# The router of the eight-expert block run inside the attention loop before it, and its score products taken from unsummed rotary parts

**Trace summary.** How to read it: one execution, slowest core, us unless ns; L and a number is a source line. 1 busy time by engine, 2 the same in 40 slices (tenths; PEclk the granted TensorE clock), 3 DMA queues, 4 the chain that set the end, 5 groups by cost and what they waited for, 6 DMA issues and landing times. The chain is left out here.

```text
span 1670.1 us, 32500 instructions
## 1 busy us (share of the span) xinstructions
PE 1169.8 (70%) x9338; PEld 896.7 (54%) x9338; DVE 1016.8 (61%) x3199; ACT 748.3 (45%) x1699; POOL 649.1 (39%) x621
## 2 busy tenths in 40 slices
PE   3995333078785005998998349998999987189995
PEld 2884222067664004777676215555555655178885
DVE  5777555245443344687888527888888886255662
ACT  3661111044332015777776225666656655144441
POOL 2774777647777510000000041233333433314443
PEclk9997555589998557999999669999999998589998
DMA  5112111566553530000000011111111110465550
GB/s 135 43 33 47 54 53 53 96 162 165 151 152 95 176 85 13 14 13 19 13 13 7 14 45 15 14 23 29 30 32 26 32 26 27 112 188 167 161 165 27
DMA packets 142796, 113.74 MB, mean 68 GB/s; under 512 B 31619, under 2 KB 132102, under 8 KB 142726
## 3 DMA queue, kind: packets, MB, share of 16 engines
q1 hardware_dynamic: 128134, 80.73, 19.5%
q0 software_dynamic: 14592, 32.17, 5.6%
HBM read 68.83 MB, written 39.82 MB: 65 GB/s over the span
## 5 line engine op out<-in xcount | busy, mean ns | idle before, releaser
L2282 POOL DMA_INDIRECT results_b<-tile_y,tile_index x156 | 156.0, 1000 | 71.2 <-issue 46.1
L2152 PE MATMUL bank<-tile_down,tile_hidden 128*128 128x128 f32 x1232 | 163.5, 277 | 0.2 <-issue 0.2
L2152 PEld LDWEIGHTS bank<-tile_down,tile_hidden 128*128 128x128 f32 x1232 | 158.4, 193 | 8.4 <-issue 0.3
L1578 ACT ACTIVATE d_prob<-d_prob 128x512 f32<-128x512 f32 x128 | 80.1, 626 | 153.7 <-DVE d_prob L1296 153.5
L1646 POOL MEMSET d_keys<- 128x8192 f32 x1 | 6.9, 6924 | 360.7 <-POOLq L259 360.7
L1882 POOL DMA_INDIRECT rows_b<-route_row,route_index x128 | 122.7, 959 | 49.9 <-issue 46.3
L2282 POOL DMA_INDIRECT out_dram<-tile_y,tile_index x76 | 80.5, 1059 | 135.6 <-DVE tile_y L2251 118.3
L2138 PE MATMUL bank<-tile_x_rest,tile_w_high 128*128 128x512 f32 x230 | 105.8, 460 | 16.3 <-DVE tile_x_rest L2234 11.5
L1447 PEld LDWEIGHTS bank<-ident,d_prob 128*128 128x128 f32 x512 | 55.2, 144 | 107.7 <-ACT d_prob L1578 64.7
L1447 PE MATMUL bank<-ident,d_prob 128*128 128x128 f32 x512 | 84.8, 289 | 26.7 <-ACT d_probT L1585 26.1
L2124 PE MATMUL bank<-ident,tile_rows 128*128 128x128 f32 x232 | 38.7, 292 | 84.8 <-DMA tile_rows<-rows_b 57.7
(11 more groups left out here) (305 smaller groups left out, 3216.5 us busy)
## 6 DMA issues: line engine op xcount, KB each, us to landing
tile_rows<-rows_b SPq DMA_DIRECT2D x39, 260.0 KB, 3.0
tile_rows<-rows_e SPq DMA_DIRECT2D x19, 514.0 KB, 4.1
tile_up<-L_ffn_expert_wv_dram SPq DMA_DIRECT2D x19, 512.0 KB, 3.4
combine_got<-results_b SPq DMA_DIRECT2D x16, 512.0 KB, 4.7
tile_up<-L_ffn_W_dram SPq DMA_DIRECT2D x39, 128.0 KB
tile_down<-L_ffn_W_dram SPq DMA_DIRECT2D x39, 128.0 KB, 2.4
tile_down<-L_ffn_expert_proj_dram SPq DMA_DIRECT2D x19, 256.0 KB, 2.8
x_rows<-x_dram SPq DMA_DIRECT2D x8, 512.0 KB, 7.2
```

Source lines behind the costliest of these rows:

```text
L1578: nc.scalar.activation(prob[:, n % 4, :], prob[:, n % 4, :], ACT.Exp, scale=SCALE).then_inc(powered.sem, 1)
L2152: last = nc.tensor.matmul(tiles(bank_y[b], r), tiles(hidden[:, b, j, :], r), down_w[:, q, j, :], start=j == 0 and r == 0, stop=j == NK - 1 ...
L2282: pool.indirect_dma_start(moe.dst[:, :], bass.IndirectOffsetOnAxis(ap=index[q][r][:, 0:1], axis=0), y[:, q, r, :], None).then_inc(sent[q], 16)
```

**Timings so far.**

- time of the profiled execution: 1671.78 us
- span of its profile: 1670.1 us
- attention loop, TensorE busy nearly without a gap: about 30 to 138 us
- router, from the first scatter table to the last scatter: about 146 to 328 us
- expert tiles, first work on TensorE: from about 336 us
- busy over the whole span, PE / DVE / ACT / POOL: 1169.8 / 1016.8 / 748.3 / 649.1 us
- mean granted TensorE clock: 0.858 of full

**Task.**

```python
x = x + retention(layernorm(x), ctx, ctx, Wq, Wk, Wv)  # qh = xpos(q Wq), kh = xpos(k Wk), v = ctx Wv
                                                       # xpos(a) = a * cos + rotate_half(a) * sin
                                                       # scores = (qh kh^T) * decay_mask; out = scores v
h = layernorm(x)
scores = h @ Wg                                        # 8 experts
top, idx = top_k(scores, 2); probs = softmax(top)
x = x + sum over the two experts e of probs[e] * (silu(h @ W1[e]) @ W2[e])
```

**Modification.**

1. The router becomes a class `Router`, and its work for a group is done in the attention loop, three to six steps after the group entered it. The separate loop and the statistics stage before it are gone. GpSimd now issues the scatters inside the attention loop.
2. The sums of the rotary parts on GpSimd are gone. The scores of a group are accumulated in PSUM from four products of the parts (q1 k1 + q2 k1 + q1 k2 + q2 k2).
3. The split remainder of the rounded inputs (`take_rest`) moves from GpSimd to VectorE. The row norms move from VectorE to ScalarE.
4. The fourth projection shares a PSUM bank with the first, since the router takes a bank.

```diff
 # TensorE
             def score(t, b):
-                pe.wait_ge(summed.sem, summed.at(t))
+                pe.wait_ge(rotated.sem, rotated.at(t))
                 pe.wait_ge(masked.sem, masked.at(t - 1))
                 for r in range(GR):
-                    last = nc.tensor.matmul(tiles(bank_s, r), tiles(qk[:, b, 1, :], r), tiles(qk[:, b, 0, :], r),
-                                            start=True, stop=True)
+                    for n, (i, j) in enumerate(((2, 0), (2, 1), (3, 0), (3, 1))):
+                        last = nc.tensor.matmul(tiles(bank_s, r), tiles(part[:, b, i, :], r),
+                                                tiles(part[:, b, j, :], r), start=n == 0, stop=n == 3)
...
-            def step(s, odd):
+            def step(s, q):
+                odd = q % 2
+                router.rank(pe, s - 6)
+                turn_rows(s - 5, (q - 5) % 4)
                 project(s - 2, odd, 0)
                 turn(s - 1, 1 - odd)
                 score(s - 3, 1 - odd)
+                if live(s - 5):
+                    pe.wait_ge(r_copied.sem, r_copied.at(s - 5))
+                    pe.wait_ge(router.placed.sem, router.placed.at(s - 6, 2))
+                router.score(pe, s - 5, rT)
                 project(s - 2, odd, 1)
                 turn_z(s - 1, 1 - odd)
                 project_v(s - 2, odd)
                 mix(s - 3, 1 - odd)
-            pipelined(pe, 3, step)
+            pipelined(pe, 6, step, NG, 4)
 # VectorE
-            def step(s, odd):
-                rotate(s - 2, odd)
+            def step(s, q):
+                odd = q % 2
+                rotate(s - 2, odd, 0)
+                rotate(s - 2, odd, 1)
+                router.place(dve, s - 6, (q - 6) % 4)
+                rotate(s - 2, odd, 2)
+                rotate(s - 2, odd, 3)
+                router.weigh(dve, s - 6, row[:, (q - 6) % 4, :, :, :])
                 mask(s - 3, 1 - odd)
+                take_rest(s - 1, 1 - odd, 0)
                 add(s - 3, 1 - odd)
-            pipelined(dve, 3, step)
+                dve.wait_ge(added.sem, added.at(s - 3))
+                take_rest(s - 1, 1 - odd, 1)
+                take(s - 3)
+                router.collect(dve, s - 3)
+                router.take_scores(dve, s - 5)
+                router.choose(dve, s - 5)
+                router.settle(dve, s - 3, r_normed)
+            pipelined(dve, 6, step, NG, 4)
+            router.plan_tiles(dve)
 # ScalarE
+            def step(s, q):
+                odd = q % 2
+                copy_rows(s - 5)
+                norm_rows(s - 4, (q - 4) % 4)
                 norm(s, odd)
                 copy_turned(s - 1, 1 - odd)
+                router.guess(act, s - 3)
                 copy_v(s - 2, odd)
+                label_rows(s - 4, (q - 4) % 4)
+                router.power(act, s - 5)
 # GpSimd
-                for j in range(2):
-                    add_parts(s - 1, 1 - odd, j)
-                    take_rest(s, odd, j)
+                for i in range(top):
+                    scatter(s - 6, (q - 6) % 4, i)
 # in Router: the rank product waits for the choice
+    def rank(self, pe, t):
+        pe.wait_ge(self.chosen.sem, self.chosen.at(t, self.CHOICE))
+        nc.tensor.matmul(self.bank_rank[:, 0:GR * E], self.before[:, :], self.both[:, :], start=True, stop=False,
+                         skip_group_check=True)
```

More of the change, by code:

```diff
@@ L302, in _, with __init__, make_tables, iota @@
             prepare(nc, k, phase)
-def phase_a(m, k, dram):
+class Router:
+    def __init__(self, m, k, moe, bank_score, bank_rank, rings=2):
+        self.m, self.nc, self.k, self.moe = m, m.nc, k, moe
+        top = moe.top
+        self.bank_score, self.bank_rank = bank_score, bank_rank
+        E = moe.E
+        sb = lambda n, shape, dt=F32: m.sb(f"router{moe.E}_{n}", shape, dt)
+        self.stats, self.tmp = sb("stats", [P, GR, 6]), sb("tmp", [P, 6, GR])
+        self.mean, self.var, self.rstd, self.away = (sb(n, [P, GR]) for n in ("mean", "var", "rstd", "away"))
+        self.index = [sb(f"index{b}", [P, top, GR], mybir.dt.int32) for b in range(rings)]
+        self.result_row, self.prefer = sb("result_row", [P, RT]), sb("prefer", [P, E])
+        self.before, self.ones = sb("before", [P, P], BF16), sb("ones", [P, P], BF16)
+        self.scores, self.rest, self.w = (sb(n, [P, GR, E]) for n in ("scores", "rest", "w"))
+        self.pick, self.picked = (sb(n, [P, top, GR, E]) for n in ("pick", "picked"))
+        self.slots, self.slot = sb("slots", [P, GR, E]), sb("slot", [P, top, GR])
+        self.narrow = sb("narrow", [P, 3, GR])
+        self.both = sb("both", [P, GR * E], BF16)
+        self.best, self.widest = sb("best", [P, top, GR]), sb("widest", [P, GR])
+        self.plan_tables, self.plan_tiles, self.fill_spare, self.fill_ends = plan(m, moe)
+        self.zeroed, self.made = m.sem(f"router{E}_zeroed"), m.sem(f"router{E}_made")
+        self.norm_done = m.count(f"router{E}_norm_done", 8)
+        self.guessed = m.count(f"router{E}_guessed", 2)
+        self.taken = m.count(f"router{E}_taken")
+        self.CHOICE = 5 * top + 1 + (1 if top == 2 else 0)
+        self.chosen = m.count(f"router{E}_chosen", self.CHOICE + (1 if top == 2 else 0))
+        self.powered = m.count(f"router{E}_powered")
+        self.weighed = m.count(f"router{E}_weighed", 3)
+        self.placed = m.count(f"router{E}_placed", 5)
+        self.scored, self.ranked = m.count(f"router{E}_scored"), m.count(f"router{E}_ranked")
+        self.TABLES = 7
+    def make_tables(self, pool):
+        nc, moe, made = self.nc, self.moe, self.made
+        def iota(t, pattern, start, per_partition=0):
+            nc.gpsimd.iota(t, pattern, base=start, channel_multiplier=per_partition,
+                           allow_small_or_imprecise_dtypes=True).then_inc(made, 1)
+        nc.gpsimd.memset(self.before[:, :], 1.0).then_inc(self.zeroed, 1)
+        nc.gpsimd.memset(self.ones[:, :], 1.0).then_inc(made, 1)
+        iota(self.prefer[:, :], [[-1, moe.E]], moe.E)
+        iota(self.result_row[:, :], [[moe.top * P, RT]], 0, moe.top)
+        iota(moe.base[:, :], [[moe.CAP, moe.E]], 0)
+        iota(moe.end[:, :], [[moe.CAP, moe.E]], 0)
+        iota(moe.fill_rows[:, :, :, moe.W - 1], [[GT, moe.E + moe.spare], [P, GR]], moe.top * TOK, 1)
+        pool.wait_ge(self.zeroed, 1)
+        nc.gpsimd.affine_select(out=self.before[:, :], in_=self.before[:, :], compare_op=ALU.is_gt, fill=0.0, base=0,
+                                pattern=[[1, P]], channel_multiplier=-1).then_inc(made, 1)
+        nc.gpsimd.memset(moe.fill_rows[:, :, :, 0:moe.W - 1], 0.0).then_inc(made, 1)
+        self.plan_tables(pool)
+        pool.wait_ge(made, self.TABLES + 1)
+    def linked(self, dve, count, t, n):
+        def link(ins):
+            n[0] += 1
+            ins.then_inc(count.sem, 1)
+            dve.wait_ge(count.sem, count.at(t, n[0]))
+        return link
+    def collect(self, dve, t):
+        if not live(t):
+            return
+        c, n = self.norm_done, [1]
+        link = self.linked(dve, c, t, n)
+        dve.wait_ge(c.sem, c.at(t, 1))
+        moments(self.nc.vector, link, self.stats, [self.tmp[:, i, :] for i in range(2, 6)], self.mean[:, :],
+                self.var[:, :])
+        assert n[0] == 4
+    def guess(self, act, t):
+        if not live(t):
+            return
+        act.wait_ge(self.norm_done.sem, self.norm_done.at(t, 4))
+        self.nc.scalar.activation(self.tmp[:, 0, :], self.var[:, :], ACT.Ln, bias=self.k.eps[:, 0:1]
+                                  ).then_inc(self.guessed.sem, 1)
+        act.wait_ge(self.guessed.sem, self.guessed.at(t, 1))
+        self.nc.scalar.activation(self.tmp[:, 1, :], self.tmp[:, 0, :], ACT.Exp, scale=-0.5
+                                  ).then_inc(self.guessed.sem, 1)
+    def settle(self, dve, t, used):
+        if not live(t):
+            return
+        c, w, n = self.norm_done, self.tmp, [4]
+        link = self.linked(dve, c, t, n)
+        dve.wait_ge(used.sem, used.at(t - 1))
+        dve.wait_ge(self.guessed.sem, self.guessed.at(t))
+        newton_rsqrt(self.nc.vector, link, self.var[:, :], w[:, 1, :], w[:, 2, :], w[:, 3, :], self.rstd[:, :])
+        link(self.nc.vector.scalar_tensor_tensor(self.away[:, :], self.mean[:, :], -1.0, self.rstd[:, :], ALU.mult,
+                                                 ALU.mult))
+        assert n[0] == c.per
+    def score(self, pe, t, rT):
+        if not live(t):
+            return
+        E = self.moe.E
+        for r in range(GR):
+            last = self.nc.tensor.matmul(self.bank_score[:, r * E:(r + 1) * E], tiles(rT, r), self.k.gate_w[:, :],
+                                         start=True, stop=True)
+        last.then_inc(self.scored.sem, 1)
+    def take_scores(self, dve, t):
+        if not live(t):
+            return
+        dve.wait_ge(self.scored.sem, self.scored.at(t))
+        self.nc.vector.tensor_copy(self.scores[:, :, :].rearrange("p r e -> p (r e)"), self.bank_score
```

(208 more changed lines are left out.)

375 lines of the change are left out of this document (13 added, 362 removed).

**Forecast.** TensorE's step and VectorE's tail were taken to add up in one ring. Start 30 us, filling 30, fourteen steps 269, last steps 15, plan and end fills 20: 364 us instead of 328, 36 us slower, 1711 us, range 1678 to 1748.

**After the run.** The edit cost 3.3% of the run time.

The changed kernel took 1726.49 us (median of four runs, 1724.48 to 1735.86) beside 1674.58 us before: a ratio of 1.033, 95% interval 1.0283 to 1.0376, 52 us slower. The prediction had 1711 us with a range of 1678 to 1748.

What follows compares the result with a forecast made beforehand.

Steps and rivals of the forecast that it cites:

- the larger of the two loops' times: Joined stage: one could hope for it, some 100 us off about 328 us; not expected. Chance of faster 0.15.
- The link that closes the row: Start of TensorE's step: the rank product waits for VectorE's choice, which stands behind the addition, which waits for mix.
- The length of a step: Joined loop: TensorE's work, VectorE's work after mix and waits add to 19 us; full steps counted at 19.2 us.
- VectorE's tail: End of VectorE's step: addition, split, statistics, moments, copied scores and twelve choice steps take 6.4 us.
- waits on the way: Within a joined step: waits for the second projections, rotation and mask add about 1.7 us.
- TensorE's own work: TensorE's step: 6.6 us as before, three more score sets, and rows turned, gate and rank 1.8 us: 10.9 us.
- 1 us more: TensorE after its idle time of some 7 us a step: its clock falls, which may cost 1 us.
- The added score products: Scores in TensorE's step: three more score sets of 0.85 us each for a group.
- The start: Ahead of the joined loop's first step: the loop starts at 30 us.
- the filling: Beginning of the joined loop: five steps that fill the pipeline take 30 us.
- the fourteen steps: Middle of the joined loop: fourteen full steps of 19.2 us take 269 us.
- The last part: End of the joined stage: three last steps take 15 us, plan and end fills 20 us.

**Why the prediction was right, and where its sizes were off.**

**Main cause.** The joined loop is slower because TensorE's step and the end of VectorE's step (addition, statistics and choice of the experts) run one after the other, and the added score products lie in that row. Two orderings in the engines' queues tie them: TensorE's rank product waits for the choice, and ScalarE's copy of the turned rows stands behind the exponential of the choice. A step took 20.40 us against 6.65 and 10.1 us for the same group in two separate loops, 16.75 us. With both orderings changed and all work kept, the step was 17.11 us and the time 1686.46 us instead of 1726.49 us; with three of the four score products left out, the step was 16.93 us and the time 1680.6 us. Neither gets under the 1674.58 us of before. Whether the two gains would add is not shown: no run had both orderings changed and the three sets left out.

**That the larger of the two loops' times would not be reached.** The prediction held that the joined loop would not run at the pace of the slower of the two, the router's. Right. GpSimd's scatters, 10.1 us a group, were no limit: GpSimd was busy 15.53 of 40 us in the loop. Nor did they slow TensorE's products: with both orderings changed, projections issued beside a scatter followed each other at 0.23 us, as before. The prediction had TensorE idle some 7 us in each step; it was 6.24 us for the choice and 0.67 us for the mask.

**The link that closes the row.** The prediction named the rank product, first in TensorE's step and waiting for VectorE's choice. That was the wait that the trace shows, but not the only one. With the rank product moved behind the scores the step stayed at 20.40 us, because ScalarE's copy of the turned rows, behind the exponential of the choice, held the bank that the next transposes need (a wait of up to 5.8 us a step). With that second ordering alone changed it was 19.93 us. Only both together open the row. A third wait, the gate product behind VectorE's reading of the ranks, then takes 2.58 us.

**The length of a step.** Forecast 19.2 us, measured 20.40 us. VectorE's tail was forecast at 6.4 us and TensorE's pause was 6.24 us; of the 1.7 us forecast for waits on the way (second projections, rotation, mask) only one of 0.67 us for the mask was there. TensorE's own work was the term that was too small: 10.9 us forecast, about 13.4 us in the step (20.3 us from 196.85 to 217.16 us, less 6.24 and 0.67 us). The first 5.5 us or so behind the pause run at a granted clock of 0.50, which is 1.2 GHz: the three matmuls of a projection follow each other there at 0.43 us against 0.23 us at 2.4 GHz later in the step. The prediction had named this as 1 us more and put only 0.2 us of it into the sum. The Trainium skill, page "TensorE: Matmul & The Clock Gate", section "Wait — 56ns, not 53.3ns?", gives 426.7 and 215.7 ns from start to start for 512 columns at the two levels. The trace agrees at 1.2 GHz; at 2.4 GHz its 0.23 us, with a new weight load for each matmul, is somewhat longer. The four score sets took 4.0 us where 3.4 us had been counted.

**The added score products.** They were put at three sets of 0.85 us, 2.55 us a group. In the kernel before with nothing but this half of the change (four products, and GpSimd's sums gone), a group took 2.68 us more and the time was 1720.64 us, 46 to 47 us more. In the joined loop, leaving the three sets out made a step 3.47 us shorter: 3.1 us of products and some of the slow clock.

**The start.** Forecast: the joined loop starts at 30 us as before; the step that failed is that nothing was put down for the router's own preparations, which now stand ahead of it. Measured: its first projection came at 46.55 us. Seven fills of spare rows, which belonged to the router's own stage, now stand ahead of the first context load in SyncE's queue (issued at 37.97 us instead of 24.65 us), and VectorE's first cast takes 6.74 us instead of 0.43 us beside GpSimd's clearing of the rows that they store. With these fills put last the first projection came at 37.05 us, yet the time was 1728.11 us; in the profiles the start is 16 of the 59 us by which the expert tiles begin later, but its share in the 52 us of the time was not resolved.

**The rest of the sum.** From the first projection to TensorE's first work for the router, at 72.54 us, the filling took 26 us (30 forecast); the fourteen steps from there, the last one short, 280 us (269); from there to the end of the last scatter 33.6 us (35). The last part came out nearly right for a wrong reason: the plan was done at 373 us, but the scatters had a queue, since the last steps of VectorE take 6.9 us and a group's scatters 10.1 us, and ran to 385.76 us. The sum ends at 386 us instead of the forecast 364 us: 16.5 us of that is the start and 10.5 us the steps, less some 5 us elsewhere. The time grew by 52 us, not 36. The profile, being of the longest run, stands 9 us above the median, so the forecast missed the time by 15 us where its sum missed this profile by 22 us.

**What to carry to other kernels.**

Before two pipelined loops are joined, write down for each engine what it waits for first and what it produces last in a step: where the last product of one queue is the first need of the other, the two queues' times add, however idle each engine looks. Take away one such link and look for the next in every in-order queue, a copy behind an exponential as well as a product behind a choice, before the gain is counted. Work added to the engine in that row costs its full time and more, if a pause has just lowered its clock; and look where one-time stores that come along with the joined stage stand: put behind its first loads they brought the first projection 9.5 us forward here, though no gain in the time could be shown.

**What the runs showed of the hardware that had not been expected.**

VectorE's cast of the projection weights, 128x512 fp32, took 6.74 us in the changed kernel and 0.43 us before. GpSimd's clearing of `fill_rows` (6.56 us, from 25.92 us) ran at the same time, and the cast ended just behind it. In the kernel before, the first row norms of the router loop, two instructions, took 6.60 us beside the same clearing (6.57 us). The Trainium skill, page "SBUF — State Buffer", section "Who interferes with whom", says that VectorE's casts can take a port pair which it shares with GpSimd and which one of them holds for a whole instruction; the trace agrees.

The same work in another order changed TensorE's speed: with the rank product moved, the pause of 6 us falls ahead of one turning of a group and then the scores, and the four sets take 5.87 us (from 199.89 us, at a mean granted clock of 0.61); with both orderings changed they follow other work and take 3.74 us at a granted clock of 1.00.
